# Cross attentions: the weighted values turned by VectorE's 32x32 block transposes

### What is the reference?

```python
att = jnp.einsum('bhqd,bhkd->bhqk', q, k) / jnp.sqrt(D)
att = jnp.where(mask, att, -1000000000.0)
att = jax.nn.softmax(att, axis=-1)
y = jnp.einsum('bhqk,bhkd->bhqd', att, v)
y = y.transpose(0, 2, 1, 3).reshape(B, Tq, C)
return y @ W_c
```

### What does the change do?

In both stages VectorE transposes the value bank in blocks of 32 x 32 from PSUM to SBUF (`Ot`), takes the reciprocals of the sums, scales into `On`, and after two groups transposes blocks back into `OT`. The four-step path by TensorE and ScalarE is gone, and with it the steps "turn" and "back" of the `W` ring. Since the block transposes leave the heads of two groups interleaved, the rows of the output weights (and the value bias of the second stage) are reordered on the host by `turned_order`. `OT` has two buffers, alternating by batch. The first stage:

```diff
-            at[("turn", b, g)] = o + PER_G * (g + 1) + 5.2
-        for c, t in enumerate((24.9, 39.2)):
-            at[("back", b, c)] = o + t
+        for m, t in enumerate((19.4, 35.4)):
+            at[("back", b, m)] = o + t
-    RINGED = ("norm", "qk", "rot", "v", "turn", "back", "out", "mt")
-    BY_ACT = ("norm", "qk", "v", "back", "value")
+    RINGED = ("norm", "qk", "rot", "v", "out", "mt")
+    BY_ACT = ("norm", "qk", "v")
...
-                elif kind == "turn":
-                    dst = free_bank(st)
-                    pe.wait_ge(s_act, nth_act[("value", b, n, NT - 1)])
-                    for i in range(NT):
-                        m = pe.transpose(dst[:, i * P:(i + 1) * P], Oraw[:, n % 2, i * P:(i + 1) * P], ident)
-                    m.then_inc(s_full, 1)
-                elif kind == "back":
-                    dst = free_bank(st)
-                    pe.wait_ge(s_dve, nth_dve[("turn", b, 2 * n + 1)])
-                    for i in range(NT):
-                        m = pe.transpose(dst[:, i * P:(i + 1) * P], O[:, i, n * P:(n + 1) * P], ident)
-                    m.then_inc(s_full, 1)
...
-                elif kind == "value":
-                    act.wait_ge(s_valued, nth_value[st])
...
-                    act.copy(Oraw[:, n % 2, :], src).then_inc(s_act, 1)
...
-                elif kind == "back":
-                    act.wait_ge(s_full, nth_full[st])
...
-                    act.copy(OT[:, n, :], src).then_inc(s_act, 1)
...
-                elif kind == "turn":
-                    dve.wait_ge(s_full, nth_full[st])
...
-                    dve.reciprocal(rinv[:, :, :], src4[:, :, :, D]).then_inc(s_inv, 1)
-                    dve.wait_ge(s_inv, nth_turn[st])
-                    dve.tensor_tensor(O[:, :, n * 4 * D:(n + 1) * 4 * D].rearrange("p i (j d) -> p i j d", d=D), src4[:, :, :, 0:D],
-                                      rinv[:, :, :].unsqueeze(3).to_broadcast([P, NT, 4, D]), ALU.mult).then_inc(s_dve, 1)
+                elif kind == "value":
+                    dve.wait_ge(s_valued, nth_value[st])
+                    if nth_lift[st] > 1:
+                        dve.wait_ge(s_scaled, nth_lift[st] - 1)
+                    dve.transpose(Ot[:, :, :].rearrange("p c d -> p (c d)"), src).then_inc(s_dve, 1)
+                    dve.wait_ge(s_dve, nth_dve[st])
+                    dve.reciprocal(rinv[:, :], Ot[:, :, D]).then_inc(s_inv, 1)
+                    dve.wait_ge(s_inv, nth_lift[st])
+                    dve.tensor_tensor(On[:, :, n % 2, :], Ot[:, :, 0:D], rinv[:, :].unsqueeze(2).to_broadcast([P, T // 32, D]),
+                                      ALU.mult).then_inc(s_scaled, 1)
+                elif kind == "back":
+                    dve.wait_ge(s_scaled, nth_lift[("value", b, 2 * n + 1, NT - 1)])
+                    if b >= 2:
+                        dve.wait_ge(s_full, nth_full[("out", b - 2, 1, 1)])
+                    dve.transpose(OT[:, b % 2, n, :], On[:, :, :, :].rearrange("p c r d -> p (c r d)")).then_inc(s_dve, 1)
```

More of the change, by code:

```diff
@@ L220, in spread_attention @@
     act_steps = sorted(act_steps + ACT_DMA, key=lambda st: -28.95 if st[0] == "stack" else at[st])
-    act_steps = [st for st in act_steps if st in finishing(act_steps) and (st[0] != "value" or st[3] == NT - 1)]
-    dve_kinds = ("rot", "turn", "out", "mt")
+    act_steps = [st for st in act_steps if st in finishing(act_steps)]
+    dve_kinds = ("rot", "value", "back", "out", "mt")
     dve_steps = finishing(in_order(("max", "stat") + dve_kinds, lambda st: soon(st, 0.3) if st[0] in dve_kinds else at[st]))
@@ L225, in spread_attention @@
                        key=lambda st: soon(st, 0.3) if st[0] in dve_kinds else at[st])
+    dve_steps = [st for st in dve_steps if st[0] != "value" or st[3] == NT - 1]
     nth_act = counted([st for st in act_steps if st[0] in BY_ACT])
@@ L229, in spread_attention @@
     nth_mhi = counted([st for st in act_steps if st[0] == "mt"])
-    nth_turn = counted([st for st in dve_steps if st[0] == "turn"])
+    nth_lift = counted([st for st in dve_steps if st[0] == "value"])
     pool_steps = in_order(("root", "rope", "mall"))
@@ L258, in spread_attention @@
         V = s.sb("V", [P, 2, NT, H, 2 * D])
-        Oraw, O, OT = s.sb("Oraw", [P, 2, T]), s.sb("O", [P, NT, C]), s.sb("OT", [P, KC, T])
-        rinv = s.sb("rinv", [P, NT, 4])
+        Ot, On, OT = s.sb("Ot", [P, T // 32, 32]), s.sb("On", [P, T // 32, 2, D]), s.sb("OT", [P, 2, KC, T])
+        rinv = s.sb("rinv", [P, T // 32])
         stats, mv, rstd, half, eps = s.sb("stats", [P, NT, 6]), s.sb("mv", [P, NT, 2]), s.sb("rstd", [P, NT]), s.sb("half", [P, NT]), s.sb("eps", [P, NT])
@@ L274, in spread_attention @@
         s_guarded, s_maxed, s_scored, s_exped, s_valued = (s.sem(n) for n in ("guarded", "maxed", "scored", "exped", "valued"))
-        s_stat, s_root, s_htok, s_high, s_mhi, s_inv = (s.sem(n) for n in ("stat", "root", "htok", "high", "mhi", "inv"))
+        s_stat, s_root, s_htok, s_high, s_mhi, s_inv, s_scaled = (s.sem(n) for n in ("stat", "root", "htok", "high", "mhi", "inv", "scaled"))
         s_rope, s_mall = s.sem("rope"), s.sem("mall")
@@ L399, in pe_program @@
                             pe.wait_ge(s_load, 16)
-                        pe.wait_ge(s_act, nth_act[("back", b, KC - 1)])
+                        pe.wait_ge(s_dve, nth_dve[("back", b, KC - 1)])
                     for c in range(KC):
-                        m = pe.matmul(dst[:, part * C:(part + 1) * C], OT[:, c, i * P:(i + 1) * P], wo[:, c, :],
+                        m = pe.matmul(dst[:, part * C:(part + 1) * C], OT[:, b % 2, c, i * P:(i + 1) * P], wo[:, c, :],
                                       start=(c == 0), stop=(c == KC - 1))
@@ L456, in act_program @@
                     act.activation(PT[:, pt_slot[st], :, :], S[:, slot[st], :, :], ACT.Exp).then_inc(s_exped, 1)
-                elif kind == "value":
-                    act.wait_ge(s_valued, nth_value[st])
-                    before = ("turn", b, n - 2) if n >= 2 else ("turn", b - 1, n + 2)
-                    if before in nth_full:
-                        act.wait_ge(s_full, nth_full[before])
-                    act.copy(Oraw[:, n % 2, :], src).then_inc(s_act, 1)
                 elif kind == "mt":
@@ L503, in act_program @@
                     maxima_dmas(act, n, s_mrow_act)
-                elif kind == "back":
-                    act.wait_ge(s_full, nth_full[st])
-                    if b:
-                        act.wait_ge(s_full, nth_full[("out", b - 1, 1, 1)])
-                    act.copy(OT[:, n, :], src).then_inc(s_act, 1)
         def dve_program(dve):
@@ L569, in dve_program @@
                     dve.tensor_tensor(low, row, parts[:, n, 0, :].bitcast(F32), ALU.subtract).then_inc(s_early, 1)
-                elif kind == "turn":
-                    dve.wait_ge(s_full, nth_full[st])
-                    if b:
-                        dve.wait_ge(s_full, nth_full[("back", b - 1, n // 2)])
-                    src4 = src.rearrange("p (i j d) -> p i j d", i=NT, d=2 * D)
-                    dve.reciprocal(rinv[:, :, :], src4[:, :, :, D]).then_inc(s_inv, 1)
-                    dve.wait_ge(s_inv, nth_turn[st])
-                    dve.tensor_tensor(O[:, :, n * 4 * D:(n + 1) * 4 * D].rearrange("p i (j d) -> p i j d", d=D), src4[:, :, :, 0:D],
-                                      rinv[:, :, :].unsqueeze(3).to_broadcast([P, NT, 4, D]), ALU.mult).then_inc(s_dve, 1)
+                elif kind == "value":
[13 more added lines that the diff above has]
+                    dve.transpose(OT[:, b % 2, n, :], On[:, :, :, :].rearrange("p c r d -> p (c r d)")).then_inc(s_dve, 1)
                 elif kind == "out":
@@ L752, in window_attention @@
                 at[("value", b, g, k)] = o + PER_G * g + 3.15 + k
-            at[("turn", b, g)] = o + PER_G * g + 8.7
         for u in range(UNITS):
@@ L761, in window_attention @@
                 at[("v", b, m, part)] = o + t + 0.4 + 0.3 * part
-        for c, t in enumerate((18.7, 26.7)):
-            at[("back", b, c)] = o + t
+        for m, t in enumerate((10.9, 18.9)):
+            at[("back", b, m)] = o + t
         for m, t in enumerate((27.4, 31.4)):
@@ L796, in finishing @@
         return [st for st in steps if st[0] not in last_part or st[3] == last_part[st[0]]]
-    RINGED = ("norm", "qk", "rot", "v", "turn", "back", "out", "mt", "fix")
-    BY_ACT = ("norm", "qk", "v", "back", "value")
+    RINGED = ("norm", "qk", "rot", "v", "out", "mt", "fix")
+    BY_ACT = ("norm", "qk", "v")
     ACT_DMA = [("stack", 0, 0, 3), ("mdma", 0, 0)]
@@ L841, in window_attention @@
     act_steps = sorted(act_steps + ACT_DMA, key=lambda st: -28.95 if st[0] == "stack" else at[st])
-    act_steps = [st for st in act_steps if st in finishing(act_steps) and (st[0] != "value" or st[3] == NT - 1)]
-    dve_kinds = ("rot", "turn", "out", "mt", "fix")
+    act_steps = [st for st in act_steps if st in finishing(act_steps)]
```

(10 more changed lines are left out.)

### Where does the old version spend its time?

The page is one execution under the profiler, slowest core; times in us unless marked ns, Lnnn a source line. Parts: engine busy times, 40 slices in busy tenths (PEclk is TensorE's granted clock), DMA queues, the critical chain, the costliest instruction groups (busy, mean ns, idle before and its releaser), DMA issues. The chain is left out here.

```text
span 3009.4 us, 52607 instructions
## 1 busy us (share of the span) xinstructions
PE 2707.5 (90%) x18012; PEld 1681.0 (56%) x18013; DVE 1889.3 (63%) x3173; ACT 1443.2 (48%) x2295; POOL 1106.9 (37%) x854
## 2 busy tenths in 40 slices
PE   7997999999868899999999999999989999966998
PEld 4774333333335556665656565656545555556997
DVE  5775776767658765656565657566645555474555
ACT  2342566666668753434343434343335555543333
POOL 3233323232036343435343434343443333153333
PEclk9998899999979999999999999999999999958999
DMA  5002222222111000000000000000043222146665
GB/s 159 0 0 71 56 55 59 54 59 53 34 57 43 1 1 2 1 1 1 1 1 1 1 1 1 2 1 1 1 113 79 71 69 68 45 114 233 216 217 194
DMA packets 102991, 160.74 MB, mean 53 GB/s; under 512 B 28349, under 2 KB 63432, under 8 KB 97160
## 3 DMA queue, kind: packets, MB, share of 16 engines
q1 hardware_dynamic: 97784, 147.88, 17.1%
q0 software_dynamic: 3408, 8.46, 0.8%
q10 hardware_dynamic: 1600, 1.61, 0.2%
HBM read 91.79 MB, written 14.96 MB: 35 GB/s over the span
## 5 line engine op out<-in xcount | busy, mean ns | idle before, releaser
L1714 DVE TENSOR_REDUCE self_nmax<-self_SM 128x2 fp32r<-128x1024 f32 x256 | 313.3, 1224 | 233.9 <-PE self_SM L1603 233.9
L1692 ACT ACTIVATE self_PT<-self_ST 128x1024 f32<-128x1024 f32 x256 | 262.7, 1026 | 345.7 <-PE self_ST L1628 345.3
L522 DVE TENSOR_REDUCE cross_nmax<-cross_S 128x2 f32<-128x1024 f32 x256 | 311.9, 1224 | 153.6 <-PE cross_S L347 152.7
L1759 POOL TENSOR_TENSOR self_U<-self_PT 128x1024 f32<-128x1024 f32 x64 | 153.9, 2404 | 633.8 <-ACT self_PT L1692 633.8
L456 ACT ACTIVATE cross_PT<-cross_S 128x1024 f32<-128x1024 f32 x256 | 260.7, 1025 | 120.8 <-PE cross_S L358 120.0
L1762 POOL TENSOR_TENSOR self_U<-self_U,self_PT 128x1024 f32<-128x1024 f32 x128 | 303.2, 2368 | 33.1 <-ACT self_PT L1692 28.5
L1638 PE MATMUL self_W<-self_PT,self_V 128*64 128x512 f32 x1024 | 243.1, 618 | 19.9 <-ACT self_PT L1692 15.0
L1186 DVE TENSOR_REDUCE cross_nmax<-cross_S 128x4 f32<-128x1024 f32 x128 | 156.7, 1225 | 141.8 <-PE cross_S L984 141.7
L1734 DVE RECIPROCAL self_rcp<-self_W 128x512 f32<-128x512 f32 x64 | 214.7, 3354 | 34.5 <-PE self_W L1645 33.8
L1112 ACT ACTIVATE cross_PT<-cross_S 128x1024 f32<-128x1024 f32 x128 | 131.0, 1023 | 119.8 <-PE cross_S L1000 119.8
L1638 PEld LDWEIGHTS self_W<-self_PT,self_V 128*64 128x64 f32 x1024 | 73.9, 141 | 165.8 <-issue 134.2
(11 more groups left out here) (458 smaller groups left out, 7053.0 us busy)
## 6 DMA issues: line engine op xcount, KB each, us to landing
moe_staged<-in_L_ffn_W SPq DMA_DIRECT2D x36, 1024.0 KB
cross_ks<-cross_parts SPq DMA_DIRECT2D x384, 64.0 KB, 2.2
cross_qs<-cross_parts SPq DMA_DIRECT2D x376, 64.0 KB, 2.3
all_x<-in_L_ffn_W SPq DMA_DIRECT2D x14, 1024.0 KB
all_x<-sorted_rows SPq DMA_DIRECT2D x83, 130.0 KB, 2.2
cross_cT<-in_ctx_T SPq DMA_DIRECT2D x16, 512.0 KB, 4.6
sorted_rows<-all_spare_row SPq DMA_DIRECT2D x1, 5460.0 KB, 23.8
all_x<-in_x SPq DMA_DIRECT2D x8, 512.0 KB, 4.0
```

The costliest lines, as they stand in the source:

```text
L522: dve.tensor_reduce(nmax[:, g % 2, 0:R, n % PER_G], S[:, slot[st], :, :], AX.X, ALU.max, negate=True).then_inc(s_maxed, 1)
L1692: act.activation(PT[:, k, :, :], ST[:, :, :], ACT.Exp).then_inc(exped.sem, 1)
L1714: dve.tensor_reduce(nmax[:, i, 0:P:D], SM[:, :, :], AX.X, ALU.max, negate=True).then_inc(maxed.sem, 1)
L1759: pool.tensor_tensor(U[:, c % 2, :, :], PT[:, 0, :, :], PT[:, 1, :, :], ALU.add).then_inc(added.sem, 1)
```

### What were the times without the change?

| | us |
|---|---|
| median of three runs | 3010.13 (3006.3 to 3011.44) |
| span of the profiled execution | 3009.4 |
| TensorE busy | 2707.5 (90%) |
| VectorE busy | 1889.3 (63%) |
| ScalarE busy | 1443.2 (48%) |
| GpSimd busy | 1106.9 (37%) |

### Faster or slower?

Change in run time: -1.8%.

The kernel took 2953.07 us (median of four runs, 2949.46 to 2961.16) beside 3009.31 us (3006.3 to 3011.44) for the kernel before: a ratio of 0.9822, 95% interval 0.9804 to 0.9839, or 56 us less. The forecast had been 31 us less, and its range ended at 2958 us.

What follows compares the result with a forecast made beforehand. The prediction took TensorE to bound both cross attention stages. It summed 21 + 2 us in the second and 9 us in the first to 32 us off 3010, and predicted 2979 us, range 2958 to 3003.

Steps and rivals of the forecast that it cites:

- the time outside the two stages stays: Rest of the kernel: no term given; the sum off 3010 us holds only the two cross attention stages, 32 us.
- What bounds the stages: Both cross attentions: bound by TensorE, busy 471 of 500 us in the first and 294 of 300 us in the second.
- What TensorE loses: Both stages: 24 TensorE transposes per batch go, 58 us as upper bound, about three quarters counted, 43 us.
- What VectorE gains: Both stages: six VectorE transposes of 128x512 per batch at about 0.65 us, 4 us a batch, 31 us a stage.
- In the first stage I lose some 12 us to longer waits: First cross attention: VectorE's added block holds up maxima and value bank; of 21 us some 12 lost, 9 left.
- Nearly the full 21 us and 2 us more: Second cross attention: VectorE idles before most maxima, exponential waits shorten; nearly 21 us gained, 2 us more from shorter tails.
- shorter tails: Second cross attention: a gain of 2 us, added to nearly the full 21 us there.

### Why was the prediction wrong?

**The main cause of the 56 us.** Three parts, by traces that together lost 58 us: 21 us from the first cross attention, 16 us from the second, where TensorE's transposes are gone (each means of three kernels with the change in that stage against three without), and 22 us from the self attention, which computes what it did before. The last comes from where its loop lies in TensorE's program. With 80 idle instructions ahead of the loop and nothing else changed, the kernel before fell from 3013 to 2996 us, its self attention from 1149.0 to 1127.5 us; with 176 in the kernel after, the self attention rose from 1126.9 to 1149.6 us.

**The step that failed most: that the time outside the two stages stays.** The forecast's sum held terms for the two stages alone, 32 us (3010 less 32 is 2978; 2979 was written), and put everything else at nothing without a reason. The traces lost 38.8 us in the two stages, and with that sum the kernel would have ended at about 2971 us, within the range. The missing term is the 22.1 us of the self attention. The page before had the sign: the self attention's `issue` idle time on one matmul group, 10.7 us in all, where every other wait of its matmuls names an engine.

**What bounds the stages: right.** Both were taken to be bound by TensorE. It is busy 508 of 546 us in the first stage after the change and 405 of 420 us in the second.

**What TensorE loses: right.** For the transposes that go, 43 us were counted, three quarters of what they are busy. From the first value projection to the last output product of each stage its busy time fell from 528.5 to 507.8 us and from 423.7 to 405.3 us, 39 us together. The two stretches of the kernel before (window, length, busy us by engine, granted clock, DMA share, GB/s):

```profile
280.30:850.30 570.00, 528.45 (x2859) 207.96 (x2860) 377.22 (x449) 347.26 (x456) 149.03 (x138) 0.96 0.21 53
2204.40:2639.10 434.70, 423.67 (x3888) 221.91 (x3887) 232.23 (x324) 230.21 (x328) 144.93 (x124) 0.99 0.28 68
```

**What VectorE gains: right.** 0.65 us for a VectorE transpose of 128x512 was the estimate, 0.71 and 0.70 us were measured; its busy time in the first stage rose from 377.2 to 406.9 us, 30 us for a forecast of 31. The Trainium skill ("VectorE: DVE Perf Modes", section "The three transpose paths") says that this transpose turns blocks of 32 x 32 and no whole 128 x 128; the diff agrees, since it has to reorder the weights' rows for it.

**"In the first stage I lose some 12 us to longer waits": wrong.** Of the 21 us that TensorE's transposes are busy there, 12 were to be lost because VectorE's added work makes TensorE wait longer, which left 9. The stage gained 21 us (24.4 in the profiled pair). TensorE's idle time there did not grow: it went from 41.5 to 37.8 us in that pair, and from 42.1 to 40.4 us as the mean of three kernels without and three with the change in this stage. VectorE's work does cost: doubling one transpose in the finished kernel cost 0.44 us apiece, and the waits on the maxima, by VectorE's reduction and by the DMA that carries them, grew from 56 to 74 us. But the old path had waits of its own, which the forecast left in place. Of the waits of TensorE's matmuls the largest that is gone is that of the value products for VectorE's sine product to free a shared bank, 8.0 us in each of the three kernels with the old path in this stage and in no row with the new one. Against it, the waits of the score products on the maxima and their DMA grew from 5.7 to 10.0 us in the profiled pair. TensorE's weight loads waited 13.1 us for VectorE's product out of the turned bank, 9.8 us ahead of the first transposes, and 5.0 us ahead of those back. All four rows are gone:

```profile
PEld cross_W L433 <- DVE cross_O L577: 13.1, 25, 0.5
PEld cross_W L385 <- DVE cross_mrow L545: 9.8, 25, 0.5
...
PE cross_W L377 <- DVE cross_rsin L554: 8.0, 6, 1.3
...
PEld cross_W L391 <- DVE cross_rsin L554: 5.0, 6, 0.8
```

(who waited for whom, us in total, times, longest; the kernel before, first stage). That the waits removed with the path paid for the waits that VectorE's work adds is the reading that fits; how much each is worth was not measured apart.

**"Nearly the full 21 us and 2 us more" in the second stage: too much.** The waits on ScalarE's exponentials were to get shorter and the whole of TensorE's 21 us and 2 us of shorter tails to come through. The stage gained 16 us (14.4 in the profiled pair). TensorE's busy time fell by 18.4 us, and its idle time rose from 11.0 to 15.0 us: the waits of all on the second stage's exponentials went from 41.0 to 50.4 us and those on its maxima from 6.5 to 11.2 us. With the transposes gone from between the score products, TensorE reaches the next pair of score products earlier and waits there for ScalarE's exponential to free the slot; this is read from the rows, and no kernel tried it by itself.

### What carries over to other kernels?

Where a change removes or adds instructions ahead of a long loop, its effect on the loop is a term of its own: read the `issue` idle time inside the loop body, count how many blocks of 256 instructions the body reaches into before and after (nine and eight here; no other pair was measured), and compare unchanged stages first once there is a second trace. Price a moved step by the waits of the whole path that goes as well as by its busy time; and price the work that comes on an in-order engine by doubling it in the finished kernel, which here told 0.44 us apiece in one stage and 0.12 us in the other.

### What did the runs show of the hardware that was not expected?

**The late instructions cost twice.** Between two fixed maxima of one loop iteration around the late instruction, the kernel before took 2.27 us longer than after (19.70 for 17.43 us; 1.99 to 2.63 us over five iterations); later in the same iteration it took another 1.70 us longer (10.92 for 9.22 us). The granted clock tells why: in three windows of 4 us of the kernel before, TensorE is first half idle (1.94 us busy of 4), and then runs at 0.60.

```profile
1284.50:1288.50 4.00, 1.94 (x20) 1.57 (x20) 4.00 (x3) 2.13 (x4) 3.74 (x2) 1.00 0.00 0
1288.50:1292.50 4.00, 4.00 (x14) 1.05 (x12) 0.28 (x1) 0.51 (x2) 0.00 (x0) 0.60 0.02 4
1292.50:1296.50 4.00, 3.61 (x26) 2.13 (x24) 1.82 (x2) 1.61 (x2) 0.00 (x0) 0.98 0.00 0
```

0.60 is a mean over the window of 2.4 and 1.2 GHz. The same gap of the same work after stays at the full clock:

```profile
1259.00:1263.00 4.00, 2.36 (x18) 1.17 (x20) 2.73 (x3) 1.34 (x4) 2.27 (x1) 1.00 0.00 0
1263.00:1267.00 4.00, 3.60 (x24) 1.66 (x22) 1.23 (x1) 1.25 (x2) 0.00 (x0) 1.00 0.00 0
```

The gap is in every iteration of both kernels. Before, the iterations ran 143.2 to 143.7 us, nearly all with a stretch at the lower clock; after, three ran 139.5 to 139.8 us and two, with such a stretch, 142.8 and 141.2 us. In the self attention the clock was at 1.2 GHz for 34 us before and 14 us after, so that by estimate (34 - 14) / 2 = 10 us of the 22 come by way of the clock, and 6 x 2.2 = 13 us by way of the instructions, together roughly the 22.1 us measured. That the clock followed the place of the loop is shown by 17 us at 1.2 GHz in the kernel before with 80 instructions more and 34 us in the kernel after with 176 more, 14 us with the change in the first stage alone and 31 us with it in the second alone, and 21 us at place 49 with the transpose done twice; why the longer iteration meets the drop each time and the shorter seldom is not shown.

**Idle instructions on TensorE's queue are not free.** The 176 semaphore increments moved the first stage's first value projection by 19.3 us, the 80 by 5.6 us: by estimate (19.3 - 5.6) / 96 = 0.14 us for each beyond the wait (8.1 us) that hides the first ones.
